# Dense products issued in parts of two matmuls between the attention chunks

**Profiler page.** How to read it: one execution, slowest core, us unless ns; L and a number is a source line. 1 busy time by engine, 2 the same in 40 slices (tenths; PEclk the granted TensorE clock), 3 DMA queues, 4 the chain that set the end, 5 groups by cost and what they waited for, 6 DMA issues and landing times.

```text
span 2321.2 us, 36739 instructions; the slowest of 8 cores (2307.3 to 2321.2 us)
## 1 busy us (share of the span) xinstructions
PE 1816.0 (78%) x13578; PEld 640.3 (28%) x13578; DVE 1170.6 (50%) x2038; ACT 1315.9 (57%) x985; POOL 330.0 (14%) x582
## 2 busy tenths in 40 slices
PE   3577778888877787878877787878887788887776
PEld 1222222223222232323222232223322232222222
DVE  5455545445545645436445655545546544543323
ACT  1324565666754565666664465666674456576762
POOL 0111111111112111111111211111011211010000
PEclk9789989989999898989999899999998999998978
DMA  7574302115022221313113131312313031111111
GB/s 222 145 231 101 84 17 67 53 60 137 28 87 69 73 87 55 83 50 110 56 69 91 51 83 69 91 51 76 98 69 91 33 73 60 55 37 37 55 46 46
DMA packets 65026, 179.63 MB, mean 77 GB/s; under 512 B 5970, under 2 KB 26706, under 8 KB 64852
## 3 DMA queue, kind: packets, MB, share of 16 engines
q1 hardware_dynamic: 47956, 160.50, 20.8%
q0 software_dynamic: 16896, 16.78, 5.2%
HBM read 126.92 MB, written 67.11 MB: 84 GB/s over the span
## 4 chain that ended last, share of the span: by engine, by line
PE 57%; DVE 16%; ACT 16%; issue 9%; DMA 1%; DVEq 0%; SPq 0%; ACTq 0%; POOL 0%; POOLq 0%
ACT PT L988 14%; PE PS L536 10%; PE PS L585 9%; PE PS L514 9%; PE PS L601 7%; PE PS L625 5%; DVE bn L762 5%; PE PS L568 5%; PE PS L577 3%; PE PS L630 3%; DVE w_sb L818 2%; DVE PT L865 2%; DVE ln_sb L780 2%; PE PS L525 2%; PE PS L575 1%
## 5 line engine op out<-in xcount | busy, mean ns | idle before, releaser
L988 ACT ACTIVATE PT<-PS,bexp 128x2048 bf16<-128x2048 f32 (+3 forms) x640 | 1095.1, 1711 | 630.3 <-PE PS L601 629.1
L601 PE MATMUL PS<-q_sb,k_sb 32*128 32x512 bf16 (+3 forms) x2560 | 244.1, 369 | 188.8 <-ACT PT L988 188.1
L625 PE MATMUL PS<-PT,v_sb 128*32 128x512 bf16 (+3 forms) x2560 | 244.6, 371 | 160.0 <-DVE PT L865 152.9
L514 PE MATMUL PS<-me_w,xT_sb 128*128 128x512 bf16 x1024 | 288.7, 432 | 13.5 <-DVE me_w L939 7.4
L536 PE MATMUL PS<-lnT,wqk_w 128*128 128x512 bf16 x1024 | 256.7, 396 | 41.7 <-DVE w_sb L818 12.4
L585 PE MATMUL PS<-me_w,lnT 128*128 128x512 bf16 x1024 | 257.3, 397 | 6.0 <-DVE x_sb L805 3.2
L762 DVE BATCH_NORM_STATS2 bn<-x_sb 128x6 f32<-128x512 f32 x384 | 244.1, 678 | 2.8
L818 DVE SCALAR_TENSOR_TENSOR u_sb<-PS,bqk,cos_sb 128x512 bf16<-128x512 f32 x128 | 96.1, 751 | 295.1 <-PE PS L536 283.5
L630 PE MATMUL PS<-PT,consts_sb 128*32 128x512 bf16 (+3 forms) x2560 | 242.4, 365 | 0.0
L805 DVE SCALAR_TENSOR_TENSOR x_sb<-PS,x_sb 128x512 f32<-128x512 f32 x128 | 88.2, 689 | 222.1 <-PE PS L585 222.1
L460 POOL TENSOR_SCALAR vv<-mv 128x1 f32<-128x1 f32 x192 | 38.1, 199 | 1062.2 <-DVE mv L765 1062.1
(11 more groups left out here) (87 smaller groups left out, 1566.6 us busy)
## 6 DMA issues: line engine op xcount, KB each, us to landing
x_sb<-x SPq DMA_DIRECT2D x64, 512.0 KB, 6.1
x_d<-x_sb SPq DMA_DIRECT2D x64, 512.0 KB, 3.1
x_sb<-x_d SPq DMA_DIRECT2D x64, 512.0 KB, 3.8
out<-x_sb SPq DMA_DIRECT2D x64, 512.0 KB, 2.7
xT_sb<-xT POOLq DMA_DIRECT2D x32, 512.0 KB, 9.3
x_sb<-w_attn SPq DMA_DIRECT2D x24, 512.0 KB, 5.8
x_sb<-ffnT SPq DMA_DIRECT2D x8, 512.0 KB, 16.8
x_sb<-cprojT SPq DMA_DIRECT2D x8, 512.0 KB, 6.6
```

The source lines that it names most:

```text
L514: mm = pe.matmul(bank(bk), xT3[:, d, 128 * j:128 * j + 128], me_w[:, 1024 * d + 512 * h:1024 * d + 512 * h + 512], start=(d == 0), stop=(d ...
L601: mm = pe.matmul(PS[:, 512 * r + off:512 * r + 512], k_sb[32 * r:32 * r + 32, 2048 * kt + T * g + 128 * (c % 4): 2048 * kt + T * g + 128 * ...
L625: pe.matmul(PS[32 * r:32 * r + 32, 2048 + off:2560], v_sb[:, 2048 * kt + 512 * (c % 4) + 128 * g + 32 * r: 2048 * kt + 512 * (c % 4) + 128 ...
L988: act.activation(PT4[:, e % 2, :, off:], PS3[:, 0:4, off:], AF.Exp, bias=bexp[:, b:b + 1]).then_inc(*K.up("act_done", ("exp", n, i)))
```

**Timings so far.**

- median of 3 runs: 2317.29 us
- profiled execution: time, span of its slowest core: 2322.75 us, 2321.2 us
- spans of the 8 cores: 2307.3 to 2321.2 us
- granted TensorE clock, mean of a core: 0.921 to 0.927
- busy: TensorE, ScalarE, VectorE: 1816.0, 1315.9, 1170.6 us
- chain that ended last: TensorE, VectorE, ScalarE, issue: 57%, 16%, 16%, 9%

**Computes.**

```python
def _L0_attn_ref(x, ...):
    qkv = x @ c_attn_w.T + c_attn_b
    q, k, v = ...                               # 16 heads of 64
    q_lat, k_lat, v_lat = q @ q2l_w.T + q2l_b, k @ kv2l_w.T + kv2l_b, v @ kv2l_w.T + kv2l_b   # 64 -> 32
    q_lat, k_lat = rotary(q_lat), rotary(k_lat)
    q_for_k = q_lat @ wqk_w.T + wqk_b
    att = softmax(causal(q_for_k @ k_lat.T * L ** -0.5))
    y = (att @ v_lat) @ l2o_w.T + l2o_b
    return y @ cproj_w.T + cproj_b

def _L0_ffn_ref(x, weight, disha):
    return x @ weight.T + pooled(x) @ disha     # pooled: sum over the 16 groups of 64

x = x + 0.5 * _L0_ffn_ref(_layernorm(x))        # x is (32, 2048, 1024) f32
x = x + _L0_attn_ref(_layernorm(x), ...)
x = x + 0.5 * _L0_ffn_ref(_layernorm(x))
```

**Patch.** The 8-matmul units are issued in four parts of two matmuls and `CP` in two parts; the signal to the engine that empties the bank comes with the last part. `_plan` places parts: before `PV` of a diagonal (or a group's first) chunk up to 4 units of weight, where one whole unit was allowed; 6 at the tile's start; otherwise as the pace says. The pace of the fill is set to end at 98% of the tile instead of 94% (where earlier tiles' work is in it), and `_weave` no longer puts the next tile's work ahead by the factor 0.9.

```diff
+PARTS = {"F1": 4, "QK": 4, "V": 4, "F2": 4, "CP": 2}
+def _split(o):
+    out = []
+    for k in o:
+        n = PARTS.get(k[0], 1)
+        out += [("part", k, p, n) for p in range(n - 1)] + [k]
+    return out
+def _share(k):
+    u = k[1] if k[0] == "part" else k
+    return COST.get(u[0], 0) / PARTS.get(u[0], 1)
...
-        if a and (not c or 0.9 * da / ta <= dc / tc):
+        if a and (not c or da / ta <= dc / tc):
...
-    fill = _weave(_ahead(s + 1) if s + 1 < ns else [], behind)
+    fill = _split(_weave(_ahead(s + 1) if s + 1 < ns else [], behind))
...
     def take(upto, most):
         nonlocal done, i
-        units = 0
-        while i < len(fill) and units < most and done + COST.get(fill[i][0], 0) / 2 <= upto:
-            done += COST.get(fill[i][0], 0)
-            units += COST.get(fill[i][0], 0) > 0
+        first = done
+        while i < len(fill) and done - first < most and done + _share(fill[i]) / 2 <= upto:
+            done += _share(fill[i])
             o.append(fill[i])
             i += 1
-    take(1, 1)
+    take(6, 6)
     for c in range(4 * n):
-        past += wide[c] / 0.94
+        past += wide[c] / (0.98 if behind else 0.94)
...
         if c % n >= 4 * t or c % n == 0:
-            take(total * past / span, 1)
+            take(total * past / span, 4)
         o.append(("PV", s, c))
...
-            take(total * past / span, 99)
+            take(total * past / span, 999)
...
+        def share(k, p, n):
+            return range(8 * p // n, 8 * (p + 1) // n), start_unit(k) if p == 0 else dense(k)
...
-        def f1(n, j, h):
-            bk = start_unit(("F1", n, j, h))
+        def f1(n, j, h, p=3, of=4):
+            ds, bk = share(("F1", n, j, h), p, of)
             K.wait_ge(pe, "pe", "xt_in", n)
-            for d in range(8):
+            for d in ds:
...
-            mm.then_inc(*K.up("pe_done", ("F1", n, j, h)))
+            if p == of - 1:
+                mm.then_inc(*K.up("pe_done", ("F1", n, j, h)))
```

More of the change, by code:

```diff
@@ L121 @@
 COST = {"F1": 8, "QK": 8, "V": 8, "F2": 8, "CP": 5, "R": 3, "T2": 4, "T3": 4, "NQ": 1, "NK": 1}
+PARTS = {"F1": 4, "QK": 4, "V": 4, "F2": 4, "CP": 2}
[8 more added lines that the diff above has]
+    return COST.get(u[0], 0) / PARTS.get(u[0], 1)
 def _cost(o):
-    return sum(COST.get(k[0], 0) for k in o)
+    return sum(_share(k) for k in o)
 def _weave(a, c):
-    ta, tc = max(_cost(a), 1), max(_cost(c), 1)
+    ta, tc = max(sum(COST.get(k[0], 0) for k in a), 1), max(sum(COST.get(k[0], 0) for k in c), 1)
     o, da, dc = [], 0, 0
@@ L526, in turn, with qk @@
             mm.then_inc(*K.up("pe_done", (what, n, j)))
-        def qk(n, m):
-            bk = start_unit(("QK", n, m))
+        def qk(n, m, p=3, of=4):
+            ds, bk = share(("QK", n, m), p, of)
             for j in range(4):
@@ L534, in qk @@
                 K.wait_ge(pe, "pe", "dve_done", ("fold", 2 * m + 1))
-            for d in range(8):
+            for d in ds:
                 mm = pe.matmul(bank(bk), wqk_w[:, 1024 * d + 128 * m:1024 * d + 128 * m + 128],
                                lnT2_3[:, d, :], start=(d == 0), stop=(d == 7))
-            mm.then_inc(*K.up("pe_done", ("QK", n, m)))
+            if p == of - 1:
+                mm.then_inc(*K.up("pe_done", ("QK", n, m)))
         def rope(n, m):
@@ L559, in spread, with value @@
             pe.matmul(bank(bk, 128), ones, diag[:], start=True, stop=True).then_inc(*K.up("pe_done", ("MB", n)))
-        def value(n, j):
-            bk = start_unit(("V", n, j))
+        def value(n, j, p=3, of=4):
+            ds, bk = share(("V", n, j), p, of)
             K.wait_ge(pe, "pe", *emptied(("T2", n, j)))
@@ L566, in value, with project, f2 @@
                 K.wait_ge(pe, "pe", "dve_done", ("fold", 23))
-            for d in range(8):
+            for d in ds:
                 mm = pe.matmul(bank(bk), lnT2_3[:, d, 128 * j:128 * j + 128], wv_w[:, 512 * d:512 * d + 512],
                                start=(d == 0), stop=(d == 7))
-            mm.then_inc(*K.up("pe_done", ("V", n, j)))
-        def project(n, j, h):
-            bk = start_unit(("CP", n, j, h))
+            if p == of - 1:
+                mm.then_inc(*K.up("pe_done", ("V", n, j)))
+        def project(n, j, h, p=1, of=2):
+            gs, bk = ((0, 1) if p == 0 else (2, 3)), start_unit(("CP", n, j, h)) if p == 0 else dense(("CP", n, j, h))
             K.wait_ge(pe, "pe", "dve_done", ("y", n, 3))
-            pe.matmul(bank(bk), pick[0:64, :], c_eff[:, 512 * h:512 * h + 512], start=True, stop=False)
-            for g in range(4):
+            if p == 0:
+                pe.matmul(bank(bk), pick[0:64, :], c_eff[:, 512 * h:512 * h + 512], start=True, stop=False)
+            for g in gs:
                 mm = pe.matmul(bank(bk), y4[:, n % 3, g, 128 * j:128 * j + 128],
                                cp_w[:, 1024 * g + 512 * h:1024 * g + 512 * h + 512], start=False, stop=(g == 3))
-            mm.then_inc(*K.up("pe_done", ("CP", n, j, h)))
-        def f2(n, j, h):
-            bk = start_unit(("F2", n, j, h))
+            if p == of - 1:
+                mm.then_inc(*K.up("pe_done", ("CP", n, j, h)))
+        def f2(n, j, h, p=3, of=4):
+            ds, bk = share(("F2", n, j, h), p, of)
             K.wait_ge(pe, "pe", *emptied(("T3", n, j)))
-            for d in range(8):
+            for d in ds:
                 mm = pe.matmul(bank(bk), lnT3_4[:, j % 2, d, :],
@@ L587, in f2 @@
                                start=(d == 0), stop=(d == 7))
-            mm.then_inc(*K.up("pe_done", ("F2", n, j, h)))
+            if p == of - 1:
+                mm.then_inc(*K.up("pe_done", ("F2", n, j, h)))
         def scores(n, i):
@@ L675, in const_row @@
             mm.then_inc(*K.up("pe_done", "ceff"))
+        DENSE = {"F1": f1, "QK": qk, "V": value, "F2": f2, "CP": project}
         K.wait_ge(pe, "pe", "const_in", 0)
@@ L692, in pe_prog @@
                 values(*k[1:])
+            elif k[0] == "part":
+                DENSE[k[1][0]](*k[1][1:], k[2], k[3])
             elif k[0] == "F1":
```

**After the run.** New time over old: 0.9734, so faster.

The changed kernel took 2258.15 us (2254.49 to 2259.89) beside 2319.37 us of the kernel before in the same session: a ratio of 0.9734 (95% interval 0.971 to 0.9759), or 62 us less.

What follows compares the result with a forecast made beforehand. The prediction took TensorE and ScalarE taking turns as the bound where the change acts; 120 us regained, less 30 for matmul changes and 20 for late bias, plus 5 from the clock, gave 75 off 2317: 2242 us, between 2185 and 2325.

Steps and rivals of the forecast that it cites:

- the main term: Where scores and values wait: spreading dense blocks as quarters over nearly every chunk brings back 35% of 341 us, 120 us.
- the charge for the late bias: At each tile's start: ending fill at 98% puts the next bias near its first exponential, 1 to 1.5 us each, 20 us.
- the gain of the clock: TensorE's granted clock, 0.74 in a stretch with little work: fewer gaps lift it a little, perhaps 5 us.
- the two waits: TensorE's idle time ahead of scores for the exponential, 188.1 us, and ahead of values for the mask, 152.9 us.
- the sum of 75 us: Whole kernel: 120 - 30 - 20 + 5 = 75 us off 2317 us.
- Diagonal chunks have it between scores and values, just where the mask is waited for.: In diagonal chunks: quarters of about 0.45 us give fill during the mask's wait; part of the 120 us.
- About 300 more changes between narrow and full matmuls, 30 us.: On TensorE: parts add about 300 changes between narrow and full matmuls at about 0.10 us each, costing 30 us.

**Why the prediction was right in size and wrong in its reasons.**

The forecast was 2242 us with a range of 2185 to 2325 us; 2258 us were measured. The direction, the range and the size of the main term held. Which part of the change earns it, the charge for the late bias and the gain of the clock did not, and a term is missing.

**The main cause of the outcome.** The main cause is the new pace: the fill ends at 98% instead of 94% of a tile, and the factor of 0.9 that put the next tile's work ahead is gone. With whole units as before and the new pace alone, the kernel took 0.981 of the time before, 44 us less. With everything else of the change and the old pace it took 0.9999, no gain. With both it took 0.9734, 62 us less. So the pace is worth 44 us without the rest of the change and all 62 us with it; the rest is worth nothing without the pace and 18 us with it. The end of the fill alone gives 0.9894, 25 us. The largest entry in the list of waits is that of values for the mask, 152.9 us before and 111.6 us with the new pace alone. The prediction had no gain for the pace in its sum, only a charge of 20 us for the late end, and did not speak of the factor.

**What the rest of the change is made of.** Two of its pieces were measured, both in the changed kernel. At a tile's start it takes six matmuls of fill; with two instead, the ratio is 0.9856, so these places are worth about 28 us. Before the values of a diagonal chunk it allows a weight of 4, two parts; with a weight of 8 the ratio is 0.9501, 54 us less. What the splitting itself brings is not shown. By subtraction it would be 44 us with the new pace (28 - 54 + 44 = 18) and 26 us with the old one (28 - 54 + 26 = 0); no run has the parts alone, and the pieces are not independent.

**"35% of the 341 us come back, 120 us, because nearly every chunk gets some fill."** The size was right: the two waits fell from 341.0 to 210.3 us, 130.7 us. The reason was half right. Parts with the old pace took 87.5 us off these waits and no time at all off the kernel, since the waits of the fill units rose by some 76 us. Whole units with the new pace took 52.3 us off them and 44 us off the kernel. This was the step that failed in the reasoning: a wait removed was taken for time saved.

**The missing term.** TensorE's fill units wait for their banks to be copied out and for their inputs, 93.3 us before and 159.9 us after. This +66.6 us was not in the sum, and it is half of what the two counted waits gave. That the sum of 75 us still came near the measured 62 us is luck. Against the missing 67 us stand about 11 us more off the two counted waits, 20 us charged for the late bias that did not come, 5 us less for the added steps and, by the estimate below, 19 us more from the clock, together 55 us. A reason that would fit is that the units now stand closer behind those whose results or banks they need: what ended these waits were mostly VectorE's operations that empty a bank into `x_sb` or `w_sb`. No run tested it.

**"Diagonal chunks have it between scores and values, just where the mask is waited for."** The place matters: with no fill there the kernel took 1.0353 of the time before. But the kernel before had fill there, one whole unit of eight matmuls, and the change cuts it to two parts of two. In the tiles t = 0 the cover fell from 7.1 to 4.2 matmuls a chunk, and these tiles grew from 333.3 to 355.8 us in all; at one such place the mask stood in VectorE's queue behind a normalization and two pairs of layernorm statistics, and TensorE waited 3.87 us. With four parts allowed there (8.6 matmuls a chunk) these tiles took 324.9 us and the kernel 54 us less. Between the two spans, 58 us apart, 32 us are shorter waits and 25 us less busy time of TensorE. The line of the diff that changes the limit from one unit to a weight of 4 was read as more freedom; it is less.

**"About 300 more changes between narrow and full matmuls, 30 us."** The number of changes between attention and other work rose from 1348 to 1682, 334 more. But a part put between scores and values replaces a step that already cost as much: straight from scores to values, from 32-row to 32-column tiles, it is 0.315 us as well, beside 0.217 us from values to row sums. With these direct steps counted, 1915 became 2167, 252 more, which makes 25 us. The Trainium skill (TensorEngine Tiling (Array Packing), Key Properties) states that changing the tiling mode drains TensorE; the 0.10 us agrees. TensorE's busy time hardly moved, 1816.0 and 1817.4 us. Less time at half clock can have paid for the added steps; that is a reading of the numbers and no run shows it. Whether fewer, larger parts pay is open. Halves of four matmuls took 0.9675, but they also put eight matmuls instead of six at each tile's start, which took 9.8 us of waits away.

**"The late bias costs 1 to 1.5 us a tile, 20 us."** It cost nothing. At one tile's start of the changed kernel the bias is written 0.6 us after the last copy of `y` starts, but ScalarE has two operations on the row sums to do first. The first exponential of the tile starts 1.27 us after that copy in both kernels (1025.81 - 1024.54 before, 1011.19 - 1009.92 after), and so it does at all but two or three of the 16 tiles of each.

**"The granted clock lifts a little, perhaps 5 us."** It rose from 0.921 to 0.944 on the slowest cores, and the time at half clock, which is (1 - clock) x 2 x span, went from 367 to 253 us. The worth of this can only be estimated: if the 252 added steps cost 25 us of busy time, and busy time rose by 1.4 us, the clock gave some 24 us, not 5. The idle stretch at each tile's start was not priced at all, though the diff has `take(6, 6)` in place of `take(1, 1)`: before the change it is 47.3 us of waits in 16 tiles, mostly with half-clock matmuls behind it, and the change leaves 12.6 us.

Left open is how general the gain of the new pace is. With the new pace alone, the eight waits of values over 2 us in the tiles t = 2 are gone. A reason that would fit is that the fill moved against VectorE's statistics, in whose queue the mask stands, but this was not tested. Whether 98% is a good value or a lucky one for this order of work was not tried either.

**What to carry to other kernels.**

When work is split to be spread more finely, compare how much of it may stand at each place before and after, in the same unit: a limit of "one unit" (eight matmuls) turned into "four of weight" (four matmuls) nearly halved the cover of a wait, and allowing eight was worth 54 us. The same holds for an experiment: "one" kept out every whole unit but let in a part, and a limit of six took in six matmuls of quarters but eight of halves. Count the waits of the filler work too, for a wait that disappears in one column may come back in another; the sum over all releasers and the busy time is what must agree with the span. Where a change has two halves, run each alone: here one half gave 44 us and the other nothing. And look at where a loop starts anew: filling one gap of 3 us a tile with six matmuls instead of two was worth about 28 us of the whole.

**What the runs showed of the hardware.**

In the kernel before, the first scores of a tile ran at half clock in 12 of the 16 tiles of the profiled core, and the second ones, after 2.3 to 3.2 us of idling, in 15; in the changed kernel these are 8 and 8. At the start shown, TensorE was at half clock already, was left idle for 2.94 us and ran the next eight matmuls in 3.59 us, where they take 1.90 us elsewhere; given six matmuls in that time, it was back at full clock for the next scores. The clock also fell without a long gap: at 1210.29 us of the kernel before, scores took 0.61 us, and the longest idle stretch in the 10 us before them was 1.68 us.

```profile
1204.39 0.34 PE L601 MATMUL PS<-q_sb,k_sb 32*128 32x384 bf16 x4 [1.68 <-ACT PT L988]
1210.29 0.61 PE L601 MATMUL PS<-q_sb,k_sb 32*128 32x512 bf16 x4
```

A step between matmuls on 32-row tiles, on 32-column tiles and full ones cost about 0.10 us, whichever two of them it joined (from start to start 0.309 to 0.317 us in the middle at full clock, beside 0.216 us without a change), and also when the full part was only two matmuls long.
